# Second-layer keys stored set by set: which TensorE operand carries the stride

## The edit

The keys of the second layer are stored in another order: within two neighbouring row blocks (896 columns) first by the patch column x, then by the block, then by the place in the patch; the last row block alone, by x and then by place. Key tiles become 128 (or 64, for the last tile) neighbouring columns, and tiles of the last row block take one matmul in place of two. The first pass still meets its keys in the order of tokens, so it now reads them through a view: 7 keys with stride 128 (64 in the last block), then the next place. GpSimd writes the keys through the same view.

```diff
         def key_columns(group, p, n, rows):
-            return keys[group % 2][rows, p, n * QB:(n + 1) * QB]
+            if n == STEP - 1:
+                return keys[group % 2][rows, p, n * QB:(n + 1) * QB].rearrange("k (x j) -> k j x", x=STEP)
+            both = keys[group % 2][rows, p, n // 2 * 2 * QB:(n // 2 + 1) * 2 * QB]
+            return both.rearrange("k (x e j) -> k e j x", x=STEP, e=2)[:, n % 2, :, :]
...
                     o = key_columns(group, p, job[2], slice(0, 128))
+                    f, h = (a.rearrange("k (j x) -> k j x", x=STEP) for a in (f, h))
...
-                    mm(P[0:size, bank_of(job), 0:QB], query_tile(unit, p, t, rows),
+                    mm(P[0:size, bank_of(job), 0:QB].rearrange("q (j x) -> q j x", x=STEP), query_tile(unit, p, t, rows),
                        key_columns(unit.group, p, c, rows), start=True, stop=True).then_inc(scores_made, 1)
...
-                        rows, tile = slice(64 * r, 64 * r + 49), unit.tile(kt)
-                        for e in range(1 if tile < PAIRED else len(patches(tile))):
-                            size = 2 * PATCH if tile < PAIRED else PATCH
-                            mm(P[PATCH * e:PATCH * e + size, 2 * p + r, 0:QB],
-                               keys[unit.group % 2][rows, p, tile_columns(tile, e)],
-                               q_two[unit.i % 2][rows, p, :], start=True, stop=False, skip_group_check=True)
+                        rows, at, size = slice(64 * r, 64 * r + 49), 2 * PATCH * unit.tile(kt), unit.keys(kt)
+                        mm(P[0:size, 2 * p + r, 0:QB], keys[unit.group % 2][rows, p, at:at + size],
+                           q_two[unit.i % 2][rows, p, :], start=True, stop=False, skip_group_check=True)
```

## What the kernel has to compute

```python
xn = (x - mean) / jnp.sqrt(var + EPS) * gamma
qkv = jnp.einsum('oc,bcn->bon', w_qkv, xf)
sim = jnp.einsum('bhdi,bhdj->bhij', q, k) * scale
sim = sim + bias[None]
attn = _stable_softmax(sim)
out = jnp.einsum('bhij,bhdj->bhdi', attn, v)
out = jnp.einsum('oc,bcn->bon', w_out, out) + residual
```

## The kernel as it stood

| | us |
|---|---|
| median of the timed runs | 3578.81 |
| profiled execution, its own time | 3602.53 |
| its span | 3600.7 |
| TensorE matmul busy | 3420.7 (95%) |
| VectorE busy | 2591.2 (72%) |
| ScalarE busy | 2174.1 (60%) |
| GpSimd busy | 843.3 (23%) |
| TensorE busy, 1500 to 2000 / 2000 to 2500 / 2500 to 3000 / 3000 to 3500 | 492.50 / 499.21 / 499.21 / 495.28 |
| granted clock in the same four stretches | 0.98 / 0.98 / 0.99 / 1.00 |
| first pass, L744: 2800 matmuls | 595.2 |
| scores, L759: 2352 matmuls with 128 keys, 784 with 64 | 446.5 and 103.3 |

### Its profile

One profiled execution on the slowest core, in us unless ns is written; L12 is line 12 of the kernel. 1 busy time (PEld: TensorE's weight loads), 2 busy tenths in 40 slices (PEclk: granted clock), 3 DMA queues, 4 the chain that ended last, 5 costly groups with the idle time before them and its releaser, 6 DMA issues.

```text
span 3600.7 us, 65152 instructions
## 1 busy us (share of the span) xinstructions
PE 3420.7 (95%) x25058; PEld 1113.8 (31%) x25058; DVE 2591.2 (72%) x7577; ACT 2174.1 (60%) x2662; POOL 843.3 (23%) x903
## 2 busy tenths in 40 slices
PE   6989999899888999999999999999999999999997
PEld 2222222222222323334333333333333433333322
DVE  6766778888876678776776777677877677878710
ACT  3756677777877216664666655555665565655664
POOL 2243344344435211221101122101122111010100
PEclk7977789999988559999999999999999999999999
DMA  1121110000001111111111111112111112111100
GB/s 56 16 37 39 43 45 17 20 19 19 22 12 48 59 29 33 27 29 31 35 44 55 29 29 29 41 32 74 39 26 27 35 32 65 36 32 35 26 6 12
DMA packets 144349, 120.67 MB, mean 34 GB/s; under 512 B 59304, under 2 KB 139064, under 8 KB 143784
## 3 DMA queue, kind: packets, MB, share of 16 engines
q1 hardware_dynamic: 117864, 90.53, 9.7%
q0 software_dynamic: 26176, 25.98, 3.1%
HBM read 111.50 MB, written 14.59 MB: 35 GB/s over the span
## 4 chain that ended last, share of the span: by engine, by line
PE 79%; issue 9%; DVE 7%; ACT 3%; POOL 2%; DMA 1%; POOLq 0%; SPq 0%; ACTq 0%
PE P L795 24%; PE P L780 15%; PE P L744 12%; PE P L759 10%; PE P L733 6%; DVE maxes L1127 5%; PE P L817 5%; PE P L875 2%; PE P L764 1%; ACT probs L1012 1%; PE P L835 1%; ACT q_two L1027 1%; PE P L854 1%; POOL high L615 1%; PE P L849 1%
## 5 line engine op out<-in xcount | busy, mean ns | idle before, releaser
L1012 ACT ACTIVATE probs<-P 128x896 f32<-128x896 f32 (+1 forms) x2184 | 1907.0, 914 | 1180.2 <-PE P L780 884.6
L1148 DVE CUSTOM_DVE_ANT_1 junk<-P,mstage 128x448 bf16<-128x448 f32 x2800 | 1629.3, 622 | 516.2 <-PE P L744 497.6
L795 PE MATMUL P<-probs,vals 128*17 128x448 f32 (+2 forms) x8736 | 1099.6, 577 | 1.8 <-ACT sums L1090 1.3
L1127 DVE TENSOR_REDUCE maxes<-P 128x1 f32<-128x392 f32 (+1 forms) x1600 | 813.6, 559 | 237.2 <-PE P L733 231.3
L780 PE MATMUL P<-bstage,flip 128*64 128x448 f16 x5488 | 678.1, 362 | 0.0
L744 PE MATMUL P<-keys,q_stack 48*128 48x448 f16 x2800 | 595.2, 390 | 3.8 <-DVE maxes L1148 2.9
L759 PE MATMUL P<-q_two,keys 49*128 49x448 f16 (+1 forms) x3136 | 549.8, 395 | 14.9 <-ACT probs L1012 14.8
L733 PE MATMUL P<-keys,q_stack 24*128 24x392 f16 (+1 forms) x1600 | 411.5, 368 | 81.1 <-DVE maxes L1127 56.1
L759 PEld LDWEIGHTS P<-q_two,keys 49*128 49x128 f16 (+1 forms) x3136 | 195.8, 140 | 636.9 <-ACT probs L1012 529.0
L615 POOL TENSOR_SCALAR high<-projected,cst 128x448 f16<-128x448 f32 x112 | 157.0, 1402 | 853.6 <-ACT projected L1021 850.0
L780 PEld LDWEIGHTS P<-bstage,flip 128*64 128x64 f16 x5488 | 257.7, 108 | 306.8 <-issue 195.8
(11 more groups left out here) (128 smaller groups left out, 1483.4 us busy)
## 6 DMA issues: line engine op xcount, KB each, us to landing
mstage<-g_bias SPq DMA_DIRECT2D x392, 124.0 KB, 2.8
bstage<-g_bias SPq DMA_DIRECT2D x28, 558.0 KB, 5.3
keys<-d_rden POOLq DMA_DIRECT2D x42, 224.0 KB, 5.0
rwide<-d_rden POOLq DMA_DIRECT2D x42, 224.0 KB, 4.9
g_bias<-t_cols SPq DMA_DIRECT2D x112, 69.8 KB
mstage<-g_bias SPq DMA_DIRECT2D x56, 123.8 KB, 2.9
wg<-in_wg POOLq DMA_DIRECT2D x12, 386.0 KB, 4.3
src<-in_x SPq DMA_DIRECT2D x2, 1568.0 KB, 8.6
```

The lines of the kernel that those rows point to most:

```text
L795: last = mm(P[32 * h:32 * h + HD + 1, PV, 0:QB], table[0:kr, unit.tile(kt), h, :], probs[0:kr, s % 3, h, :], start=kt == 0, stop=kt == uni ...
L1012: A(probs[0:kr, s % 3, 2 * p:2 * p + 2, :], P[0:kr, 2 * p:2 * p + 2, 0:QB], ACT.Exp).then_inc(exp_done, 1)
L1127: V.tensor_reduce(out=maxes0[0:size, unit.i % 2, t, HALVES[r], c:c + 1], in_=P[0:size, bank_of(job), 0:HALF], op=ALU.max, axis=AX.X).then_ ...
L1148: V.tensor_tensor_reduce(out=junk[0:size, PLAN.nth[job] % 4, :].rearrange(rows, x=W), in0=P[0:size, bank_of(job), 0:QB].rearrange(rows, x= ...
```

## Measured

Run time went up by 19.1%.

The changed kernel takes 4263.41 us (median of 11 runs, 4234.62 to 4283.12) against 3578.81 us before (median of 10 runs); the ratio is 1.1914, with a 95% interval of 1.1874 to 1.1953. It is slower by 685 us.

A forecast was written before the change was run, and what follows sets the result against it. The prediction took TensorE to bound the second layer: 3579 us plus 756 for the stepped read, less 45 for lighter loads and merged matmuls, less 25 hidden by waits, about 4265 us. It predicted 4270 us, range 4150 to 4430.

The forecast's parts named there:

- the first pass's moving operand: First pass, second layer: reading 448 columns with step 128 or 64 costs 0.54 us more per pair, 756 us over 1400 pairs.
- The two halves of a pair slow down together: First pass: a pair's matmuls use different array rows, so 0.54 us is paid once per pair; one after the other, time is higher.
- The limit: Second layer: TensorE, busy 97 to 99 per cent from 1500 us to the end, passes queue changes on nearly one for one.
- The clock: Second layer: granted clock 0.98 or more; if it falls while the stream is slow, the time would lie higher.
- The lighter loads: Score weights: 33 ns less for each of two exposed pairs of loads in 700 steps, at most 46 us gained.
- the merged matmuls of the last row band: Scores, last row band: two 64-column loads become one; four narrow matmuls take about the time of two, some 10 us gained.
- TensorE's waits: Second layer: present waits for ScalarE and VectorE hide perhaps 25 us of the longer first pass.
- GpSimd off the path: Key storage: GpSimd's strided key writes are off the path; no time was counted for them.
- The way to the other side: First pass: if a moving read with step 128 streams at full speed, only lighter loads remain, near 3530 us.

## Looking back

### Why the prediction was right, and which of its terms were mis-sized

- **The main cause: the first pass's moving operand.** The prediction said that TensorE is the limit of the second layer, and that a first-pass matmul whose 448 moving columns lie 128 (or 64) apart would hold the queue 0.54 us longer for each pair of heads, 756 us in all. Its source was a matmul of the same size in the trace before, which held the queue 0.74 us when its moving columns lay 64 apart and 0.20 us when they lay in a row. That step held. First-pass pairs between two groups of scores went from 0.19 to 0.74 us; over all pairs after 1500 us the mean rose by 0.527 us, which makes 738 us over 1400 pairs. With this read alone put into the kernel before, it took 4295.34 us in place of 3579.31; with this read alone taken out of the changed kernel, it took 3544.68 us in place of 4263.41. The stepped read is the whole loss.
- **The two halves of a pair slow down together.** The prediction counted the price once per pair, since the two matmuls use different rows of the array. A single matmul with the stepped read held the queue 0.74 us, and a pair held it 0.74 us too, not twice that: the halves overlap at the slow rate as well.
- **The limit was read a little wrong.** The prediction has TensorE busy 97 to 99 per cent of each stretch from 1500 us to the end. It was 98.5 to 99.8 per cent up to 3500 us and 76 per cent in the 100 us behind, but the last first-pass matmul starts at 3437.7 us, so the loss lies where TensorE is the limit.
- **The clock nearly stays.** The prediction named a falling clock as a reason for a longer time. The granted clock was 0.97 to 1.00 in the second layer after 0.98 to 1.00, so nearly always at the upper of its two levels (2.4 GHz); an estimate from these shares puts the difference at some 20 us of the 685.
- **The lighter loads: the split was wrong.** The prediction gave up to 46 us to the 33 ns saved on each score load, some 10 us to the merged matmuls of the last row band, and 45 us to both. The load did fall from 128 to 97 ns, but of the two score pairs of a common step only the first became shorter, by some 0.04 us, so it gave some 24 us in all. The merged matmuls gave more than was thought. Four narrow ones held the queue 0.39 us where two wide ones held it 0.23, and the first pass behind them 0.33 in place of 0.19 us: a step of the last row band went from 1.11 to 0.67 us, 37 us over 84 such steps. With both and without the stepped read the kernel gained 35 us by the medians (interval 15 to 68 us), and its second layer 65 us in the one trace of it, so the two errors partly cancelled.
- **Few waits were there to absorb the longer first pass.** The prediction let 25 us of TensorE's waits vanish behind it. The idle time ahead of scores and first pass fell from 18.7 us (14.9 and 3.8) to 12.4 us, so about 6 us went.
- **GpSimd off the path.** Its strided key writes took 2.21 us (median) after 1.04 us before. The kernel without the stepped read kept them and was faster than the kernel before, so they cost nothing that shows.
- **The way to the other side.** The prediction saw one way to a gain, near 3530 us: a moving read with step 128 at full speed. Every step that was tried was slower than a row; with no step in the read the kernel did take 3544.68 us.

By the terms as measured, 738 us for the stepped read less 65 us for the loads and the merged matmuls less 6 us of waits gives 667 us; the second layer took 666 us longer (2370.0 to 3036.3 us). That the total of 4263 us lies so near the predicted 4265 us is in part luck. By these terms the price of the read was put 18 us too high, what the waits absorb 19 us too high, and the gain of the loads and merged matmuls 20 us too low. The 19 us between the 666 us of the layer, in one trace of each kernel, and the 685 us between the medians have no cause that a run shows.

What the step costs was then measured, step by step, on the kernel before, with nothing but the view of the first pass changed: from 2 bytes between columns (0.19 us a pair) to 8 (0.38 us), 14 (0.68 us) and 128 bytes (0.74 us). A rival was that an innermost dimension of only 7 elements costs by its restarts; runs of 7 neighbouring columns took 0.24 us, so that is 0.05 us of it, and the step of 14 bytes had runs of 64 columns and was slow all the same. The Trainium skill's page "SBUF — State Buffer", in the note on cachelines in the section "Door 1: The DMA port swizzle", says that SBUF is read in lines of 16 bytes and that a line wants two or more hits for full bandwidth. The direction agrees with the runs, and so does the near equality of 14 and 128 bytes. The number of hits doesn't: with a step of 8 bytes there are two columns to a line, and the rate was halved, so the measurement decides. An estimate from that page's 16 bytes and the measured quarter rate: if every line visited costs at least the time of four columns, 8 bytes would cost twice a row and 14 bytes 3.5 times, against the measured 2.0 and 3.6.

### What to carry to other kernels

Before a layout is changed so that weights load in a row, ask which moving operand takes over the step: a weight load of 128 columns paid 31 ns for a step of 14 bytes, partly hidden, where a pair of matmuls with moving operands of 448 columns paid 0.49 us for the same step. Look for an instruction in the trace that already reads in the way planned, and read its price from its start to the next start. In f16, moving columns that lie 8 bytes apart already stream at half rate here (a step of 4 bytes wasn't run), so rearrange on the way into SBUF, on an engine with time to spare, rather than in the view of a matmul: GpSimd's strided writes took 1.17 us more each and cost nothing that shows. A second copy of the keys, one order for each reader, wasn't tried.

### What was not expected of the hardware

- **The price isn't a switch.** Steps of 8, 14 and 128 bytes between moving columns gave 2.0, 3.6 and 3.9 times the time of a row.
- **PSUM has a price too, and a smaller one.** With the keys read in runs of 64 and PSUM written with step 28 bytes, the common first-pass matmul of the changed kernel lasted 537 to 583 ns in place of 351 to 400, and the kernel took 3768.7 us, 224 us more than with both in a row. The Trainium skill's page "SBUF — State Buffer", in the same note on cachelines, says that PSUM has lines of 8 bytes and that writes which aren't in a row slow matmuls; the run agrees.
- **A narrow load was slower than a wide one.** Loads of 64 columns with stride 7 took 176 ns, those of 128 columns 128 ns; in a row it was 103 ns for 64 columns and 92 to 97 ns for 128. The Trainium skill's page "TensorE: Matmul & The Clock Gate", in the section "Weight-path perf modes — Fast Weight Load (FWL) and DoubleRow", says that a faster way of loading is on when there are 128 weights and the type isn't fp32; these durations agree with that.
